# Attention with heads of eight: scores from half-height operands into two of four banks, in steps of two units

### What does this kernel compute?

```python
Q = proj(query, Wq, bq)      # (B, 16 heads, 128, 8)
K = proj(key, Wk, bk)
V = proj(value, Wv, bv)
scores = jnp.einsum('bhqd,bhkd->bhqk', Q, K) / jnp.sqrt(jnp.float32(dk))
scores = scores + bias[None]                    # layer 1 only
scores = jnp.where(mask == 0, -jnp.inf, scores) # layer 1 only
weights = jax.nn.softmax(scores, axis=-1)
context = jnp.einsum('bhqk,bhkd->bhqd', weights, V)
return context.transpose(0, 2, 1, 3).reshape(B, S, D) @ Wo.T + bo
```

### What does the change do?

A step now handles two units, p = 0 to 7 in a group. Two units share a sequence and a pair of head positions. Q is kept in two copies (s = 0, 1), each with two of the four quadrants set to zero by a per-partition factor. Each score matmul contracts over 64 rows: rows 0 to 63 write into one bank, rows 64 to 127 into the next, in alternation, of four score banks. Scores are issued three steps ahead, and there are eight probability buffers. The two score banks come from the value-product banks (one instead of two) and from the separate banks for values and routing: values are projected in `pj`, and the output projection and all routing steps share `ob`. The route steps and the next group's steps get new places. An unused function, `experts_ffn`, is also removed from the file.

```diff
-    STATS, APPLY, NORM, QUERIES, KEYS, VALUES = 1, 2, 4, 6, 8, 12
-    OUT, ADD = 3, 5
-    RT = dict(stats=6, apply=8, turn=9, logits=10, choose=11, exp=12, rank=12, weigh=12, place=13, wt=14, bias=15,
-              add=15)
+    KEEP = 8
+    AHEAD = 3
+
+    STATS, APPLY, NORM, QUERIES, KEYS, VALUES = 0, 1, 1, 2, 3, 6
+    OUT, ADD = 1, 2
+    RT = dict(stats=2, apply=3, turn=3, logits=4, choose=5, exp=5, rank=5, weigh=6, place=6, wt=6, bias=7, add=7)
...
-        sc = [ps(f"scores{i}") for i in range(2)]
+        sc = [ps(f"scores{i}") for i in range(4)]
         pt = ps("turned")
-        po = [ps(f"pv{i}") for i in range(2)]
-        va = ps("va")
-        rt = ps("route")
-        QT = sb("QT", [P, UN, NR, W])
+        po = ps("pv")
+        ob = ps("out")
+        QT = sb("QT", [P, UN, 2, W])
...
+                    banks = [sc[(2 * p + f) % 4] for f in range(2)]
                     if mask_row is not None:
...
+                        for bank in banks:
+                            nc.tensor.matmul(bank[:, :], pick[:, u, :],
+                                             c.masks[:, tile].unsqueeze(1).to_broadcast([P, NR, P]),
+                                             start=True, stop=False, skip_group_check=True)
+                    for s in range(2):
+                        for k in range(2):
+                            cols = slice((2 * s + k) * P, (2 * s + k + 1) * P)
+                            for f in range(2):
+                                half = slice(f * 2 * WIN, (f + 1) * 2 * WIN)
+                                ins = nc.tensor.matmul(banks[f][:, cols], QT[half, u, s, tile],
+                                                       Kx[half, u, 2 * rr + k, tile], start=mask_row is None, stop=True,
+                                                       skip_group_check=mask_row is not None)
                     ins.then_inc(scores_ready.sem, 1)
...
                 def group(t, u, first, last):
...
+                    for p in range(NP):
+                        if p + AHEAD < NP:
+                            scores(t, u, p + AHEAD, True)
                         elif not last:
...
+                            scores(t + 1, 1 - u, p + AHEAD - NP, True)
+                        turn_probs(t, 2 * p, first)
+                        if p >= 1:
+                            pv(t, u, p - 1, first)
+                        elif not first:
+                            pv(t - 1, 1 - u, NP - 1, False)
+                        turn_probs(t, 2 * p + 1, first)
+                        if p == RT["bias"] and not first:
+                            route_step(t - 1, 1 - u, p)
+                        if p == OUT and not first:
+                            project_out(t - 1, 1 - u)
+                        if p == NORM and not last:
                             nx.turn_pe(nc, pe, t + 1, pj, c.ident[:, :])
...
-                    for j in range(NR):
-                        quadrant = slice(WIN * j, WIN * (j + 1))
-                        ins = nc.vector.tensor_scalar(QT[quadrant, u, j, :], pj[quadrant, :], -SCALE, bqs[quadrant, :],
+                    for s in range(2):
+                        ins = nc.vector.tensor_scalar(QT[:, u, s, :], pj[:, :], qmask[:, s:s + 1], bqs[:, s:s + 1],
                                                       ALU.mult, ALU.add)
```

More of the change, by code:

```diff
@@ L1353, in attention8 @@
     NR = 4
-    NQ = GB * NR
+    NP = GB * 2
+    NQ = 2 * NP
     WIN = 32
@@ L1395, in attention8 @@
         nx = Norm(nc, ctx, S, name, groups=NG)
-        zeros_set = S.new("c_zeros_set", per=2, groups=1)
+        zeros_set = S.new("c_zeros_set", groups=1)
+        qmask_set = S.new("c_qmask_set", groups=1)
         biases_set = S.new("c_biases_set", groups=1)
@@ L1402, in attention8 @@
         q_copied = S.new("c_q_copied")
-        k_copied = S.new("c_k_copied")
+        k_copied = S.new("c_k_copied", per=2)
         v_ready = S.new("c_v_ready")
         vg_ready = S.new("c_vg_ready")
-        va_used = S.new("c_va_used", per=2, credit=1)
-        scores_ready = S.new("c_scores_ready", per=NQ)
+        v_taken = S.new("c_v_taken")
+        scores_ready = S.new("c_scores_ready", per=NP)
         biased = S.new("c_biased", per=NQ if rel_bias is not None else 0)
@@ L1477, in _ @@
                     if t > 0:
-                        send(t - 1, va_used.at(t, 1))
-                send(NG - 1, va_used.at(NG - 1, 2))
+                        send(t - 1)
+                send(NG - 1)
             @block.tensor
@@ L1495, in project_v, with scores @@
                                      skip_group_check=True)
                     for b in range(GB):
-                        ins = nc.tensor.matmul(va[:, b * P:(b + 1) * P], ctxT[:, u, b * P:(b + 1) * P], wv,
+                        ins = nc.tensor.matmul(pj[:, b * P:(b + 1) * P], ctxT[:, u, b * P:(b + 1) * P], wv,
                                                start=False, stop=True, skip_group_check=True)
                     ins.then_inc(v_ready.sem, 1)
[L1501 to L1507, removed]
+                def scores(t, u, p, begun):
+                    b, rr = p // 2, p % 2
+                    if b == 0:
+                        pe.wait_ge(k_copied.sem, k_copied.at(t, rr + 1))
+                    if p == 0 and mask_row is not None:
+                        pe.wait_ge(mask_ready.sem, mask_ready.at(t))
@@ L1508, in scores @@
                     if begun and rel_bias is not None:
-                        pe.wait_ge(biased.sem, biased.at(t, q - 1))
+                        pe.wait_ge(biased.sem, biased.at(t, 2 * p - 2))
                     elif begun:
-                        pe.wait_ge(exp_done.sem, exp_done.at(t, q - 1))
-                    bank = sc[q % 2]
+                        pe.wait_ge(exp_done.sem, exp_done.at(t, 2 * p - 2))
                     tile = slice(b * P, (b + 1) * P)
+                    banks = [sc[(2 * p + f) % 4] for f in range(2)]
@@ L1527, in turn_probs @@
                     for j in range(NR):
-                        ins = nc.tensor.transpose(pt[:, j * P:(j + 1) * P], prob[:, q % 4, j * P:(j + 1) * P],
+                        ins = nc.tensor.transpose(pt[:, j * P:(j + 1) * P], prob[:, q % KEEP, j * P:(j + 1) * P],
                                                   c.ident[:, :])
                     ins.then_inc(turned.sem, 1)
[L1532 to L1544, removed]
@@ new lines, in pv @@
+                def pv(t, u, p, first):
+                    b, rr = p // 2, p % 2
+                    pe.wait_ge(turned_used.sem, turned_used.at(t, 2 * p + 2))
+                    if rr == 0 and (b >= 1 or not first):
+                        pe.wait_ge(tile_out.sem, tile_out.at(t, b))
+                    for k in range(2):
+                        r = 2 * rr + k
+                        window = slice(AT - DK * r, SPAN - DK * r)
+                        for part in range(2):
+                            for j in range(NR):
+                                values = Vx[:, u, b, NR * j + r, window] if part == 0 else Ox[:, u, b, window]
+                                i = 2 * (j % 2) + k
+                                ins = nc.tensor.matmul(po[WIN * j:WIN * (j + 1), part * P:(part + 1) * P], values,
+                                                       probT[:, (2 * p + j // 2) % 4, i * P:(i + 1) * P],
+                                                       start=r + part == 0, stop=r == NR - 1, skip_group_check=True)
+                    if rr == 1:
@@ L1567, in _ @@
                 project_k(0, 0)
-                project_v(0, 0, va_used.at(0, 0))
-                for q in range(2):
-                    scores(0, 0, q, False)
+                for p in range(AHEAD):
+                    scores(0, 0, p, p >= 2)
+                project_v(0, 0)
                 def group(t, u, first, last):
-                    for q in range(NQ):
-                        if q + 2 < NQ:
-                            scores(t, u, q + 2, True)
+                    for p in range(NP):
+                        if p + AHEAD < NP:
+                            scores(t, u, p + AHEAD, True)
@@ L1579, in group @@
+                        if p == RT["bias"] and not first:
[3 more added lines that the diff above has]
+                        if p == NORM and not last:
                             nx.turn_pe(nc, pe, t + 1, pj, c.ident[:, :])
-                        if q == QUERIES and not last:
+                        if p == QUERIES and not last:
                             project_q(t + 1, 1 - u)
-                        if q == KEYS and not last:
+                        if p == KEYS and not last:
@@ L1593, in group @@
[L1593 to L1596, removed]
-                    if last:
[L1598 to L1614, removed]
+                        if p == VALUES and not last:
+                            project_v(t + 1, 1 - u)
@@ new lines, in group, with route_step @@
+                        if p != RT["bias"] and not first:
```

(168 more changed lines are left out.)

346 lines of the change are left out of this document (34 added, 312 removed).

### What does the profiler show before the change?

One profiled execution on the slowest core, in us unless ns is written; L12 is line 12 of the kernel. 1 busy time (PEld: TensorE's weight loads), 2 busy tenths in 40 slices (PEclk: granted clock), 3 DMA queues, 4 the chain that ended last, 5 costly groups with the idle time before them and its releaser, 6 DMA issues. The chain is left out here.

```text
span 3018.9 us, 59944 instructions
## 1 busy us (share of the span) xinstructions
PE 2546.5 (84%) x20879; PEld 2053.2 (68%) x20898; DVE 1868.7 (62%) x5220; ACT 1624.7 (54%) x4751; POOL 555.6 (18%) x553
## 2 busy tenths in 40 slices
PE   6999999557888883899929999999999933999957
PEld 4777777335767772799917777777777722877846
DVE  4777777896676663344416656665665697565644
ACT  4666666455655551344405565555556553767731
POOL 0000000001222334111145123212300001011115
PEclk9999999657999996899969999999999955999979
DMA  5333454000000000777644112213100000000025
GB/s 226 144 144 144 184 211 172 15 0 15 21 21 24 27 23 32 238 216 217 205 137 103 56 25 78 74 29 115 15 1 1 1 0 7 9 24 24 17 71 179
DMA packets 111812, 244.74 MB, mean 81 GB/s; under 512 B 14849, under 2 KB 53536, under 8 KB 111404
## 3 DMA queue, kind: packets, MB, share of 16 engines
q1 hardware_dynamic: 82204, 206.16, 19.4%
q0 software_dynamic: 29328, 34.77, 4.7%
HBM read 97.08 MB, written 144.70 MB: 80 GB/s over the span
## 5 line engine op out<-in xcount | busy, mean ns | idle before, releaser
L925 DVE COPY L_uT<-L_pv 128x256 f32<-128x256 f32 (+1 forms) x384 | 197.1, 513 | 199.6 <-PE L_pv L741 199.1
L729 PEld LDWEIGHTS L_turned<-ident,L_prob 128*128 128x128 f32 x1536 | 185.5, 141 | 185.5 <-issue 170.2
L1519 PE MATMUL L_scores<-L_Kx,L_QT 128*128 128x128 f32 x2048 | 291.8, 288 | 9.9 <-issue 6.0
L1519 PEld LDWEIGHTS L_scores<-L_Kx,L_QT 128*128 128x128 f32 x2048 | 274.2, 201 | 26.3 <-issue 13.4
L756 PE MATMUL L_acc<-L_vo,L_uT 128*128 128x128 f32 x2048 | 290.5, 276 | 0.1
L704 PE MATMUL L_proj<-L_kvT,near 128*128 128x512 f32 x512 | 275.0, 619 | 4.3 <-ACT L_QT L847 2.1
L863 ACT COPY L_probT<-L_turned 128x512 f32<-128x512 f32 x384 | 225.5, 587 | 97.2 <-PE L_turned L729 97.1
L920 DVE TENSOR_TENSOR L_prob<-L_prob,L_rs 128x512 f32<-128x512 f32 x384 | 265.7, 692 | 13.2
L756 PEld LDWEIGHTS L_acc<-L_vo,L_uT 128*128 128x128 f32 x2048 | 258.2, 192 | 12.5 <-issue 12.1
L913 DVE TENSOR_REDUCE L_mn<-L_scores 128x2 f32<-128x512 f32 x256 | 175.6, 686 | 143.6 <-PE L_scores L718 143.6
L857 ACT ACTIVATE L_prob<-L_scores,L_mn 128x256 f32<-128x256 f32 x512 | 241.0, 483 | 12.5 <-DVE L_mn L913 12.5
(11 more groups left out here) (386 smaller groups left out, 5255.1 us busy)
## 6 DMA issues: line engine op xcount, KB each, us to landing
moe_rows_out<-zeros SPq DMA_DIRECT2D x8, 5376.0 KB, 27.7
moe_rows_in<-zeros SPq DMA_DIRECT2D x8, 4608.0 KB, 15.5
top_rows_in<-zeros SPq DMA_DIRECT2D x8, 4352.0 KB, 14.9
L1f_w_up<-in_L_w SPq DMA_DIRECT2D x79, 256.0 KB, 3.0
L1f_w_dn<-in_L_w SPq DMA_DIRECT2D x79, 256.0 KB, 3.5
L1f_xs<-moe_rows_in SPq DMA_DIRECT2D x79, 144.0 KB, 2.1
moe_rows_out<-L1f_ys POOLq DMA_DIRECT2D x79, 128.0 KB, 3.4
L3f_xs<-top_rows_in SPq DMA_DIRECT2D x23, 272.0 KB, 2.9
```

The costliest lines, as they stand in the source:

```text
L729: ins = nc.tensor.transpose(pt[:, i * P:(i + 1) * P], prob[:, q % 4, i * P:(i + 1) * P], c.ident[:, :])
L925: nc.vector.tensor_copy(uT[:, q % 4, :, :].rearrange("p b k -> p (b k)"), po[:, 0:TU * P])\
L1519: ins = nc.tensor.matmul(bank[:, j * P:(j + 1) * P], QT[:, u, j, tile], Kx[:, u, r, tile], start=mask_row is None, stop=True, skip_group_c ...
```

### What were the times without the change?

| what | value |
| --- | --- |
| time, median of 3 (lowest to highest) | 3018.83 us (3018.23 to 3020.03) |
| profiled execution, its own time | 3020.56 us |
| span of the profiled execution | 3018.9 us |
| mean granted TensorE clock | 0.903 of full speed |
| TensorE busy | 2546.5 us, 84% of the span |
| VectorE busy | 1868.7 us, 62% |
| ScalarE busy | 1624.7 us, 54% |
| GpSimd busy | 555.6 us, 18% |

### What did the forecast say?

The prediction took TensorE-ScalarE hand-overs to bound layer 3 and the loop over GpSimd's scatter and norm to bound layer 1. Saving 50 us in each gave 3019 - 50 - 50 = 2919 us, range 2880 to 2962.

### Faster or slower?

Change in run time: +3.4%.

The changed kernel takes 3122.55 us (median of 4 runs, 3121.37 to 3126.36) against 3019.27 us before, beside it. The ratio is 1.0344, with a 95% interval of 1.0327 to 1.0362: slower by 3.4%, where 2919 us was forecast.

The account below looks back on a forecast made before the run.

Parts of the forecast that it names:

- Deeper look-ahead helps: Layer 3's attention: deeper look-ahead helps the TensorE-ScalarE hand-overs, leaving some 8% of slack: about 265 us, saving 50.
- half-height matmuls that alternate between halves: Score matmuls of layers 1 and 3: 2048 instructions fall from 292 to about 150 us, roughly 70 us per stage.
- the loop over GpSimd in layer 1: Layer 1: the next norm waits behind GpSimd's 20 us scatter; a group takes some 47 us against 54, saving about 50.
- the 50 forecast: Layer 3's attention: the stage was to fall from 315 to about 265 us, saving 50.
- 8% of slack: Layer 3: allowance over TensorE's about 232 us, level with ScalarE's 226, giving about 265 us.
- banks shared by several users: Sharing output/routing and value-product banks chains engines: 16 groups x 2 us net, about 3050 us; any slower end 0.06.

### Why was the prediction wrong?

It forecast 2919 us and the kernel took 3122.55.

**Main cause: the look-ahead of three steps at the head of a step, with four score banks.** In layer 3, scores of step p + 3 write the banks that the exponentials of units 2p + 2 and 2p + 3 read, and ScalarE takes the second of these last in step p - 1, behind its copy of that step's last transposes. At a group's edge, in both layers, the scores also need keys that ScalarE copies last in the step before. With the look-ahead set from three to two, and nothing else changed, the kernel took 3002.81 us: 120 us less, and 0.6% less than before the change. Set to two at the group's edge alone it took 3010.68 us, inside the group alone 3076.95 us.

**"Deeper look-ahead helps" was the step that failed.** The prediction took three steps ahead for slack and put no wait against it. Slack counts from the release of the bank. Before, scores of unit q + 2, at the head of step q, needed the exponential of unit q, which ScalarE takes in step q - 2, two steps earlier. After, TensorE waited 76 us in layer 3's stage (41 for keys, 35 for exponentials); before, its scores waited about 10 us there. The diff and the four banks were enough to see it: p + 3 in units is 2p + 6, less four banks is 2p + 2, and ScalarE's program puts that unit and its neighbour 2p + 3 in step p - 1, one step earlier.

**The cost in layer 3, term by term** (windows 2572 to 2895 us before, 2590 to 2995 us after): TensorE's scores fell from 143.2 to 90.5 us, its idle time rose from 14.1 to 91.2 us (window less busy), and all its other work rose from 165.7 to 223.3 us (busy less scores) though it is the same work. That is -53 + 77 + 58 = +82 us, the windows' difference. The third term wasn't in the prediction at all. With the look-ahead set to two and nothing else changed (2570 to 2880 us), the same work took 199.9 us and the scores 77.7 us, at a clock of 0.97 and not 0.87. So the clock is the likely cause of 23 us of the 58, and of 13 us of the scores, though no run changed the clock alone; the other 34 us stayed when the waits were gone. The Trainium skill, "TensorE: Matmul & The Clock Gate", under "What's actually happening", says that a clock gate is set by how busy the engine has been recently. By that rule the trace agrees: after a 3 us wait for keys the next 4 us ran at 0.50, and scores took 2.08 us and not 1.16. With the waits gone the clock came back to 0.97.

**Layer 1, in the same way** (714 to 1150 us before, 714 to 1176 us after): scores -58 us, idle +45, other work +39, together +26 us. Here the wait for keys made the loss: with two steps at the edge alone the stage took 495.0 us, against 551.1 us after the change and 523.4 us before. Inside a group three steps did no harm: in layer 1 the scores wait for VectorE's addition of the bias, not for ScalarE's exponential, so the ring isn't there. Two steps inside as well made the stage longer, 533.8 us, and VectorE's wait for scores rose from 32 to 113 us.

**Right: half-height matmuls that alternate between halves save about half of the scores' time.** At full clock a step's scores take 1.16 us; the same two units took 2 x 1.06 to 2 x 1.16 us before. With the look-ahead at two, layer 3's scores took 77.7 us against 143.2 us before, 66 us less where 70 were forecast. With the halves one after the other and two steps of look-ahead the kernel took 66 us more than with alternation. The Trainium skill, "TensorEngine Tiling (Array Packing)", under "Key Properties", says: "Different tiles can execute LdWeights and Matmul in parallel". By that, the trace agrees: 0.55 us per step depend on the order alone. Each half has its own bank, so the order of banks changed with it.

**Half right: the loop over GpSimd in layer 1.** The prediction said that the norm behind the scatter stays a wait; it doubled for TensorE, from 18.0 to 37.5 us. With the norm moved ahead of the last six indirect DMAs of a group, the changed kernel took 3079.07 us, 43 us less. But it was priced as the only limit of that stage, and the keys' wait stood beside it. That stage was to save 50 us; with the best look-ahead found it saved 29.

**Sized too high: what remains when the waits are gone.** With three steps inside a group and two at its edge in layer 1, and two steps everywhere in layer 3, the kernel took 2971.24 us, 47 us less than before, not 100. Layer 3's stage gave 20 us of the 50 forecast. (The forecast put it at 265 us; 8% of slack on 232 us would be 251.) TensorE is busy there for 276 of 310 us and not for 232. The forecast took the whole 70 us that scores lose off TensorE's busy time, but its other work now takes 199 us (276.3 less 77.1 for scores) where the busy share of before, less its scores, had left 166. Much of this is overlap that busy time had hidden: from the start of the scores to TensorE's next work it was 0.89 to 1.00 us per unit before, and 1.09 us per step of two units now. By an estimate from these, a step frees 0.69 to 0.91 us and a stage of 64 steps 44 to 58 us, not 70. How the rest divides between the clock (0.97) and the new order of work wasn't separated.

The strongest way to a slower end that the prediction named, banks shared by several users, wasn't the cause. With the banks shared and the look-ahead at two the kernel took 3002.81 us, and TensorE's largest wait in layer 3's stage was 10.5 us in all, for VectorE to take the queries out of the projection bank, which queries and keys shared before the change as well. What sharing costs by itself wasn't measured. Its price in the prediction didn't follow either: 10 us in each of 16 groups would be 160 us, and 32 were written.

### What carries over to other kernels?

Depth of look-ahead isn't slack: for each operation issued early, find the last reader of the buffer that it overwrites and the step in which that reader is issued on its own engine, and count the steps between the two, at the loop's edge as well. If a cheap change of order takes away TensorE work, look for what stands idle next, since here a wait of about 3 us also slowed the work behind it, through the clock. And where one body serves two layers, take the look-ahead of each layer from its own trace.

### What did the runs show of the hardware that wasn't expected?

- The same 16 half-height score instructions took 1.16 us when neighbours lay in different halves and 1.71 us when they lay in the same one. The same two units at full height, also 16 instructions, took 2 x 1.06 to 2 x 1.16 us. From start to start of the next work it was 1.09, 1.64 and 1.78 to 2.00 us, so half height without alternation was already cheaper by 8 to 18%.
- TensorE idle for 3.4 of 14 us, in gaps of up to 1.7 us, kept a granted clock of 1.00, while waits of 2.74 and 3.02 us were followed by 0.66 and 0.50.
- Two waits of nearly equal sum in layer 1's stage (38 us for keys, 37.5 us for the norm) were worth 56 and 41 us when one was taken away: a wait's total in the trace is not what its removal gives.
